# A routed expert layer behind attention: first expert's second weights and all biases requested ahead of the last scatter's wait

## The chip, the cores and the metric

The kernel runs on one core of a Trainium2 chip. The metric is the device time of one execution in microseconds (us), as the median of several runs.

## What is computed

The input x is (4, 32, 32, 384) in float32: four images of 1024 tokens with 384 channels. Cut to what matters, the reference is:

```
x = x + attention(ln(x))          # 12 heads, tokens grouped by argmax, then W_proj
t = t + gelu(ln(t) @ w_fc.T) @ w_proj.T
x = x + ratio_of_box_sums(ln(x))
# the routed layer, on all 4096 tokens
probs  = softmax(ln(t) @ gate_w + gate_b)          # 4 experts
masked = top-2 of probs, divided by its sum
h      = gelu(ln(t) @ w1[e] + b1[e])               # 384 -> 1536
y      = h @ w2[e] + b2[e]                         # 1536 -> 384
out    = t + sum over e of masked[e] * y
```

The change concerns only the step from the last image's routing to the first tile of the routed layer.

## The kernel before, in words

The program has one hand-written instruction order per engine, and semaphores between them. It goes image by image (b = 0 to 3) through attention, MLP and box sums. Beside the attention of image b, the tokens of image b-1 are routed: each token's row is written twice into xg_d in DRAM, once in the segment of each chosen expert. POOL does that in scatter(b) (line 784): it waits for moe_lo (the token rows split into float16 parts) and for routed (VectorE has the row numbers), issues 16 indirect DMAs (line 789), waits for scattered, all 16 landed, and increments rows_stored (line 792). Beside the images POOL also turns the expert weights into float16 pairs in w16_d (line 725).

The last image has no attention behind it. Its end goes as follows.

- VectorE normalises the tokens, ScalarE and POOL make the float16 parts (lines 989 and 818), TensorE makes the gate products (line 1309, counted in post_made), and VectorE routes (from line 1484). It increments routed (line 1558), then makes the table of tiles per expert (lines 1748 to 1759) and increments table_made.
- POOL runs scatter(3) (line 819). Behind it, it waits for table_made and x3_stored, asks for the biases b2s (line 824, four DMAs that write 768 KB together), reads two table values for the first expert (lines 827, 828), waits until the first expert's second weights are there (w2_loaded[0], line 832), and asks for the second expert's w1 and w2 (line 835, four DMAs of 1152 KB).
- ACT waits for table_made (line 1003), asks for the first expert's w1 (line 1008, two DMAs of 1152 KB), waits for rows_stored of the last scatter (line 1009), and asks for the first expert's w2 (line 1011, two DMAs of 1152 KB).
- SP waits for table_made and writes padding rows behind each expert's segment (line 651, four DMAs of 389 KB), waits until they have landed (padded, line 655) and then for rows_stored (line 656), reads two table values (lines 660, 661), and asks for the first tile (line 667), a transposing DMA of 256 token rows into tT. The rest of the rows (gates and token numbers) goes to meta (line 670).

The routed layer then runs over tiles of 256 tokens, 34 in all with these inputs, expert by expert. For a tile TensorE makes the hidden layer from tT and w1s (line 1330, 108 matmuls), ScalarE applies gelu (line 1019), VectorE splits into float16 parts (lines 1772, 1774), TensorE makes the output from them and w2s (line 1345, 72 matmuls), VectorE adds b2s and multiplies with the gate (lines 1784, 1788), and POOL adds the rows to out with an indirect DMA (line 841). tT has one buffer: the load of the next tile is asked for when the last hidden matmuls of a tile are done, beside its output matmuls. w1s and w2s have two buffers each: on entering expert e POOL asks for the weights of expert e+1.

In the views of the DMA, queue q0 carries what POOL asks for, q1 what SP asks for, and q10 what ACT asks for. ACT asks for nothing else in the whole program than the first expert's w1 and w2.

Of the kernel before, what the change touches and what calls it, by code (L numbers as in the profile page):

```python
# [13 lines left out]
B, HT, WD, C = 4, 32, 32, 384  # L14
# [41 lines left out]
OFF_SC = OFF_T3 + N_T  # L56
NP = OFF_Z + 1
# [123 lines left out]
def build(nc, x, W_qkv, W_proj, W_gp, c_fc_1, c_fc_2, c_proj_1, c_proj_2,  # L181
# [5 lines left out]
    with ExitStack() as ctx:  # L187
# [5 lines left out]
        def sem(name):  # L193
            return ctx.enter_context(nc.semaphore(name))
# [177 lines left out]
        post_made = sem("post_made")  # L372
# [44 lines left out]
        moe_lo = sem("moe_lo")  # L417
# [26 lines left out]
        rows_stored = sem("rows_stored")  # L444
        padded = sem("padded")
        table_made = sem("table_made")
# [228 lines left out]
        def _(pool):  # L675
# [41 lines left out]
            def wait_alone(semaphore, value, carrier=pool_carrier):  # L717

                pool.wait_ge(semaphore, value)
                pool.sem_inc(carrier, 1)  # L720
# [63 lines left out]
            def scatter(b):  # L784
                pool.wait_ge(moe_lo, b * 2 + 2)
                pool.wait_ge(routed, b + 1)
                for t in range(NT):
                    for k in range(2):
                        pool.indirect_dma_start(out=xg_d, out_offset=bass.IndirectOffsetOnAxis(ap=slots[:, t, k:k + 1], axis=0),  # L789
                                                in_=rout[:, t, :], in_offset=None).then_inc(scattered, 16)  # L790
                pool.wait_ge(scattered, (b + 1) * 2 * NT * 16)
                pool.sem_inc(rows_stored, 1)
# [22 lines left out]
            for hf in range(2):  # L815
                sl = slice(hf * (NT // 2), (hf + 1) * (NT // 2))
                pool.wait_ge(moe_hi, hf + 1)
                pool.tensor_tensor(t16[:, sl, C:2 * C], xn[:, sl, :], t16[:, sl, 0:C], ALU.subtract).then_inc(moe_lo, 1)
            scatter(B - 1)

            pool.wait_ge(table_made, 1)
            wait_alone(x3_stored, B * 16)
            for e in range(NE):
                pool.dma_start(b2s[:, e, :], b2[e].rearrange("(a c) -> a c", a=1).to_broadcast([P, C])
                               ).then_inc(b2_loaded, 16)
            for e in range(NE):
                first = pool.value_load(tbi[0:1, e:e + 1], min_val=0, max_val=NE * MT)
                end = pool.value_load(tbi[0:1, e + 1:e + 2], min_val=0, max_val=NE * MT)
                if e + 1 < NE:
                    if e == 0:  # L830

                        wait_alone(w2_loaded[0], 32)
                    for ws, loaded, k in ((w1s, w1_loaded, 0), (w2s, w2_loaded, 1)):
                        for j in range(2):
                            pool.dma_start(ws[(e + 1) % 2][j][:, :, :],
                                           w16_d[k, j, e + 1].rearrange("g p w -> p g w")
                                           ).then_inc(loaded[e + 1], 16)
                with pool.Fori(first, end) as i:
                    for s in range(2):
                        wait_alone(output_gated, i * 2 + (s + 1))  # L840
                        pool.indirect_dma_start(  # L841
                            out=out_tok, out_offset=bass.IndirectOffsetOnAxis(
                                ap=meta[:, :, :].bitcast(I32)[:, s, NE:NE + 1], axis=0),
                            in_=yo[:, s, :], in_offset=None, bounds_check=TOK - 1, oob_is_err=False,
                            compute_op=ALU.add).then_inc(added, 16)

                        wait_alone(added, i * 32 + (s + 1) * 16, addition_done)
# [3 lines left out]
        def _(act):  # L851
# [154 lines left out]
            act.wait_ge(chunk_stored, 2 * NE * WCH * 32)  # L1006
            for j in range(2):
                act.dma_start(w1s[0][j][:, :, :], w16_d[0, j, 0].rearrange("g p w -> p g w")).then_inc(w1_loaded[0], 16)
            act.wait_ge(rows_stored, B + 1)
            for j in range(2):  # L1010
                act.dma_start(w2s[0][j][:, :, :], w16_d[1, j, 0].rearrange("g p w -> p g w")).then_inc(w2_loaded[0], 16)
            for e in range(NE):
# [801 lines left out]
```

## Time and profile before

| | |
|---|---|
| median of 3 runs | 2376.36 us (2375.72 to 2379.01) |
| the profiled execution: its time, its span | 2376.45 us, 2374.7 us |
| TensorE matmul, weight load | 83%, 46% of the span |
| VectorE, ScalarE, POOL | 56%, 50%, 30% |
| mean granted clock of TensorE | 0.914 of full |

The span goes from the first to the last instruction; the execution's own time has 1.75 us around it. Shares of busy time are averages over stages: from about 1553 us on the program is the routed layer, and before that attention and the rest. In lists by time, a row gives the start, the busy time, the engine and line, what it writes and reads, and in brackets how long the engine had been idle and what ended it. An engine's name with a q (ACTq, SPq) is its instruction queue issuing a DMA; "to landing" is the time from that issue to the last byte.

### The profile page before, as it was taken

What the parts mean: (1) busy time and instruction counts of PE and PEld (TensorE: products, weight loads), DVE (VectorE), ACT (ScalarE), POOL (GpSimd) and SP (SyncE); (2) the same over time, 40 slices, a digit from 0 to 9 for tenths busy, and PEclk for the clock granted to TensorE, in tenths of its full rate; (3) what the DMA queues carried; (4) which work ended last, traced back from release to release, by engine and by line L of the source; (5) the groups of instructions that cost most, each with busy time, mean ns of one, the idle gap of its engine ahead of it and who ended that gap; (6) DMA issues with size and microseconds to landing.
All of it is one profiled execution on the core that took longest, in us unless ns stands there. A gap on an engine that the chain in (4) does not pass through costs nothing.

```text
span 2374.7 us, 38237 instructions
## 1 busy us (share of the span) xinstructions
PE 1962.7 (83%) x14330; PEld 1086.6 (46%) x14330; DVE 1338.8 (56%) x2616; ACT 1181.1 (50%) x2287; POOL 724.2 (30%) x1046
## 2 busy tenths in 40 slices
PE   5889867779967789966878568189999999999998
PEld 3323225323325323324421126167776777777775
DVE  5877765976765976745977437424343333333333
ACT  2699954679954689943589633112121222221211
POOL 1356011466511465610556413411111111111111
PEclk8799988789988789977799878589999999999999
DMA  5354200365410375320253200452223232221221
GB/s 177 120 151 152 65 25 1 107 181 179 138 32 1 108 173 187 114 64 1 75 139 116 93 14 1 156 153 31 37 45 96 33 89 55 33 33 29 33 34 21
DMA packets 195411, 195.52 MB, mean 82 GB/s; under 512 B 123910, under 2 KB 159306, under 8 KB 195290
## 3 DMA queue, kind: packets, MB, share of 16 engines
q1 hardware_dynamic: 169178, 111.19, 17.3%
q0 software_dynamic: 24512, 78.04, 12.3%
q10 hardware_dynamic: 1600, 4.72, 0.6%
q8 instruction: 71, 1.16, 0.2%
q14 instruction: 50, 0.41, 0.1%
HBM read 83.51 MB, written 88.36 MB: 72 GB/s over the span
## 4 chain that ended last, share of the span: by engine, by line
PE 49%; DVE 19%; DMA 9%; ACT 8%; POOL 8%; issue 5%; SPq 2%; POOLq 0%; DVEq 0%; ACTq 0%
PE ps L1330 17%; PE ps L1345 16%; ACT ps L893 4%; ACT E L901 3%; PE ps L1145 3%; DVE mn L1595 3%; DVE E L1723 3%; PE ps L1091 3%; POOL at L738 2%; DVE st L1355 2%; DMA at<-in_L_ffn_w_dram 2%; PE ps L1169 2%; PE ps L1156 2%; DMA w_d<-at 2%; POOL xg_d L789 2%
## 5 line engine op out<-in xcount | busy, mean ns | idle before, releaser
L1595 DVE TENSOR_REDUCE mn<-ps 128x1 f32<-128x1024 f32 x384 | 466.0, 1218 | 96.4 <-PE ps L1156 92.9
L1019 ACT ACTIVATE h<-ps,b1T 128x256 f32<-128x256 f32 x408 | 171.1, 470 | 664.4 <-PE ps L1330 664.4
L893 ACT ACTIVATE ps<-ps,mn 128x1024 f32<-128x1024 f32 x384 | 425.3, 1108 | 87.9 <-DVE mn L1595 87.6
L1330 PE MATMUL ps<-tT,w1s 128*128 128x256 f16 x3672 | 411.6, 275 | 47.8 <-DMA tT<-xg_d 47.8
L901 ACT ACTIVATE E<-ps 128x1024 f32<-128x1024 f32 x384 | 401.1, 1045 | 62.7 <-PE ps L1169 58.1
L1330 PEld LDWEIGHTS ps<-tT,w1s 128*128 128x128 f16 x3672 | 361.1, 98 | 96.6 <-DMA tT<-xg_d 48.7
L1345 PE MATMUL ps<-w2s,h 128*128 128x384 f16 x2448 | 403.4, 327 | 0.0
L1169 PE MATMUL ps<-qs,ks 119*128 119x512 f16 x768 | 252.0, 412 | 103.6 <-ACT E L901 72.4
L1156 PE MATMUL ps<-ks,qs 96*128 96x512 f16 x768 | 254.2, 417 | 90.3 <-ACT ps L893 68.0
L841 POOL DMA_INDIRECT out_dram<-yo,meta x68 | 106.0, 1560 | 689.1 <-DVE yo L1788 627.6
L1345 PEld LDWEIGHTS ps<-w2s,h 128*128 128x128 f16 x2448 | 239.2, 98 | 155.0
L1145 PE MATMUL ps<-E,vp 128*32 128x256 f32 x3072 | 240.6, 403 | 1.2 <-DVE vp L1605 1.1
L1772 DVE TENSOR_SCALAR h<-h 128x512 f16<-128x512 f32 x204 | 88.8, 435 | 243.0 <-ACT h L1019 243.0
L1784 DVE SCALAR_TENSOR_TENSOR yo<-ps,b2s 128x384 f32<-128x384 f32 x68 | 37.9, 558 | 291.1 <-PE ps L1345 291.1
L1169 PEld LDWEIGHTS ps<-qs,ks 119*128 119x128 f16 x768 | 56.2, 101 | 266.7 <-ACT E L901 186.4
L738 POOL TENSOR_SCALAR at<-at 128x192 f32<-128x192 f32 x192 | 132.9, 692 | 136.0 <-DMA at<-in_L_ffn_w_dram 122.7
L1156 PEld LDWEIGHTS ps<-ks,qs 96*128 96x128 f16 x768 | 47.6, 99 | 270.3 <-ACT ps L893 166.2
L1774 DVE SCALAR_TENSOR_TENSOR h<-h,h 128x512 f16<-128x512 f32 x204 | 141.2, 692 | 7.0
L1145 PEld LDWEIGHTS ps<-E,vp 128*32 128x32 f32 x3072 | 68.8, 111 | 155.8 <-issue 136.8
L1091 PE MATMUL ps<-xT,wqT 128*128 128x512 f16 x432 | 110.8, 391 | 2.5 <-DVE bandn L1424 1.6
L808 POOL TENSOR_TENSOR xn<-xb,c2b 128x384 f32<-128x384 f32 x32 | 31.8, 995 | 259.3 <-DVE xb L1673 259.3
L1295 PE MATMUL ps<-cbox,E 128*128 128x128 f32 x896 | 104.8, 276 | 0.0
(228 smaller groups left out, 2114.5 us busy)
## 6 DMA issues: line engine op xcount, KB each, us to landing
qk_d<-stg SPq DMA_DIRECT2D x72, 256.0 KB, 2.6
at<-in_L_ffn_w_dram POOLq DMA_DIRECT2D x24, 768.0 KB, 5.1
w_d<-at POOLq DMA_DIRECT2D x48, 384.0 KB, 3.2
qs<-qk_d SPq DMA_DIRECT2D x48, 192.0 KB, 2.7
ks<-qk_d SPq DMA_DIRECT2D x48, 192.0 KB, 3.0
w1s<-w_d POOLq DMA_DIRECT2D x6, 1152.0 KB, 7.1
w2s<-w_d POOLq DMA_DIRECT2D x6, 1152.0 KB, 12.4
xb<-in_x_dram SPq DMA_DIRECT2D x4, 1536.0 KB, 8.5
```

The lines of the kernel that those rows point to most:

```text
L738: pool.tensor_scalar(wc[:, sl], wc[:, sl], SW, None, ALU.mult).then_inc(chunk_scaled, 1)
L893: nc.scalar.activation(scratch, scratch, ACT.Exp, bias=mn[r % 2][:, k:k + 1], scale=-1.0, accum_out=rsum[r % 2][:, k:k + 1]).then_inc(exps ...
L901: nc.scalar.activation(E[:, t, :], p2_slot.rearrange("p a n -> p (a n)"), ACT.Exp, scale=-1.0, accum_out=csum[:, t:t + 1]).then_inc(probs, 1)
L1019: last = nc.scalar.activation(h32[:, o, :], bank(q % 3)[:, (o % 2) * TT:(o % 2 + 1) * TT], ACT.Gelu, bias=b1T[:, e * FO + o:e * FO + o + 1 ...
L1091: last = nc.tensor.matmul(dst, wqT[a][:, c, j * P:(j + 1) * P], xT[x_][:, c, hf * 512:(hf + 1) * 512], start=(m == 0), stop=(m == 3 * CC - 1))
L1145: last = nc.tensor.matmul(pv[32 * j:32 * j + 32, 0:N // 4], lhsT, rhs[:, j * (N // 4):(j + 1) * (N // 4)], start=start, stop=stop)
L1156: last = nc.tensor.matmul(p1_slots[g % 2][:, hf, :], qs[r % HB][0:3 * HD, k * P:(k + 1) * P], ks[r % HB][0:3 * HD, hf * 512:(hf + 1) * 512 ...
L1169: last = nc.tensor.matmul(p2_slot[:, hf, :], ks[p][0:k2, t * P:(t + 1) * P], qs[p][0:k2, hf * 512:(hf + 1) * 512], start=True, stop=True)
L1330: last = nc.tensor.matmul(bank(q % 3)[:, (o % 2) * TT:(o % 2 + 1) * TT], w1s[par][a][:, c, o * P:(o + 1) * P], tT[:, x_ * CC + c, :], star ...
L1345: last = nc.tensor.matmul(bank(4 + s)[:, 0:C], h16[a][:, o, sl], w2s[par][w_][:, g, r * C:(r + 1) * C], start=(o == 0 and m == 0), stop=(o ...
L1595: nc.vector.tensor_reduce(mn[r % 2][:, k:k + 1], p1_slots[g % 2].rearrange("p a n -> p (a n)"), axis=AX.X, op=ALU.min).then_inc(maxima, 1)
L1774: nc.vector.scalar_tensor_tensor(out=h16[1][:, hs, :], in0=h32[:, hs, :], scalar=SH, in1=h16[0][:, hs, :], op0=ALU.mult, op1=ALU.subtract) ...
```

## The change

POOL asks for the biases before it enters the last scatter, behind waits of its own: for moe_lo and post_made, which say that the readers of the memory in which b2s lies are done, and for x3_stored as before. ACT no longer waits for the last scatter before it asks for the first expert's w2; it waits for moe_lo instead. All waits of PE, VectorE and SP stay as they are.

```
@@ POOL
                 pool.tensor_tensor(t16[:, sl, C:2 * C], xn[:, sl, :], t16[:, sl, 0:C], ALU.subtract).then_inc(moe_lo, 1)
-            scatter(B - 1)
-
-            pool.wait_ge(table_made, 1)
+            pool.wait_ge(moe_lo, B * 2)
+            pool.wait_ge(post_made, (B - 1) * NP + OFF_SC + 1)
             wait_alone(x3_stored, B * 16)
             for e in range(NE):
                 pool.dma_start(b2s[:, e, :], b2[e].rearrange("(a c) -> a c", a=1).to_broadcast([P, C])
                                ).then_inc(b2_loaded, 16)
+            scatter(B - 1)
+
+            pool.wait_ge(table_made, 1)
             for e in range(NE):
@@ ACT
             for j in range(2):
                 act.dma_start(w1s[0][j][:, :, :], w16_d[0, j, 0].rearrange("g p w -> p g w")).then_inc(w1_loaded[0], 16)
-            act.wait_ge(rows_stored, B + 1)
+            act.wait_ge(moe_lo, B * 2)
             for j in range(2):
                 act.dma_start(w2s[0][j][:, :, :], w16_d[1, j, 0].rearrange("g p w -> p g w")).then_inc(w2_loaded[0], 16)
```

## Rows read from the trace of the kernel before

**Rows 1.** The chain that ended last, 1440 to 1565 us: start us, us, what.
```profile
1534.61 5.73 DMA xg_d<-rout,slots
1542.32 11.03 DMA tT<-xg_d
```

**Rows 2.** The same chain, 1560 to 1760 us: who is on it.
```profile
by line: PE ps L1330 51.1%; PE ps L1345 48.9%
```

**Rows 3.** Instructions in order of time, 1509.5 to 1575 us: start us, us, engine, line.
```profile
1515.60 0.74 DVE L1756 TENSOR_TENSOR tb<-tb,tiles 128x1 f32<-128x1 f32 x4
...
1516.78 0.97 ACTq L1008 DMA_DIRECT2D w1s<-w_d  x2
...
1517.78 3.92 SPq L651 DMA_DIRECT2D xg_d<-padrow  x4
...
1540.40 0.91 ACTq L1011 DMA_DIRECT2D w2s<-w_d  x2
1541.06 2.22 POOL L824 DMA_DIRECT2D b2s<-in_L_ffn_b_dram  x4 [5.50 <-DMA xg_d<-rout,slots]
1542.32 6.88 SPq L667 DMA_TRANSPOSE tT<-xg_d  x1
...
1552.84 1.51 POOL L835 DMA_DIRECT2D w1s<-w_d  x2 [9.55 <-DMA w2s<-w_d]
...
1553.39 14.51 PE L1330 MATMUL ps<-tT,w1s 128*128 128x256 f16 x108 [42.27 <-DMA tT<-xg_d]
```

**Rows 4.** The same view, 1500 to 1507 us.
```profile
1503.33 3.00 POOL L818 TENSOR_TENSOR rout<-xn,rout 128x1536 f16<-128x1536 f32 x1 [2.48 <-ACT rout L989]
...
1505.25 1.12 DVE L1503 TENSOR_TENSOR sc<-sc,red 128x32 f32<-128x32 f32 x1
```

**Rows 5.** POOL alone behind an earlier image's scatter, 550 to 557 us.
```profile
555.96 0.59 POOL L729 DMA_DIRECT2D at<-in_L_ffn_w_dram  x1 [2.78 <-DMA xg_d<-rout,slots]
```

**Rows 6.** DMA queues, 1523 to 1529 us: packets, MB, share of 16 engines.
```profile
q0 software_dynamic: 293, 0.92, 43.8%
q10 hardware_dynamic: 293, 0.90, 38.6%
q1 hardware_dynamic: 293, 0.43, 21.6%
```

**Rows 7.** DMA queues, 1530 to 1540 us.
```profile
q0 software_dynamic: 596, 1.81, 55.9%
q1 hardware_dynamic: 732, 1.06, 33.7%
q10 hardware_dynamic: 39, 0.08, 2.0%
```

**Rows 8.** L1011, the first expert's w2: ACT's queue, 1541 to 1554 us; issue to landing.
```profile
q10 hardware_dynamic: 800, 2.36, 53.0%
...
DMA to landing us min/median/max: 5.7/8.6/11.4
```

**Rows 9.** SP's queue beside POOL's weights, 1956 to 1960 us.
```profile
q1 hardware_dynamic: 266, 0.07, 7.5%
```

**Rows 10.** Undisturbed tile load of 1568.19: its first 0.85 us, the whole, issue to landing.
```profile
q1 hardware_dynamic: 452, 0.12, 78.0%
...
q1 hardware_dynamic: 1568, 0.39, 38.1%
...
tT<-xg_d SPq DMA_TRANSPOSE x1, 3.7
```

**Rows 11.** All 34 tile loads, L667: issue to landing.
```profile
DMA to landing us min/median/max: 3.5/3.7/15.9
```

**Rows 12.** Change from the second to the third expert, in order of time.
```profile
1947.38 1.63 POOL L835 DMA_DIRECT2D w1s<-w_d  x2 [4.46 <-issue]
...
1951.39 8.07 SPq L667 DMA_TRANSPOSE tT<-xg_d  x1
...
1963.76 8.47 PE L1330 MATMUL ps<-tT,w1s 128*128 128x256 f16 x76 [0.95 <-DMA tT<-xg_d]
```

More of the change, by code:

```diff
@@ L818, in _ @@
                 pool.tensor_tensor(t16[:, sl, C:2 * C], xn[:, sl, :], t16[:, sl, 0:C], ALU.subtract).then_inc(moe_lo, 1)
-            scatter(B - 1)
-            pool.wait_ge(table_made, 1)
+            pool.wait_ge(moe_lo, B * 2)
+            pool.wait_ge(post_made, (B - 1) * NP + OFF_SC + 1)
             wait_alone(x3_stored, B * 16)
@@ L825, in _ @@
                                ).then_inc(b2_loaded, 16)
+            scatter(B - 1)
+            pool.wait_ge(table_made, 1)
             for e in range(NE):
@@ L1008, in _ @@
                 act.dma_start(w1s[0][j][:, :, :], w16_d[0, j, 0].rearrange("g p w -> p g w")).then_inc(w1_loaded[0], 16)
-            act.wait_ge(rows_stored, B + 1)
+            act.wait_ge(moe_lo, B * 2)
             for j in range(2):
```

## The prediction

> **What bounds the kernel now.** I read the chain that ended last first, in time order. Before the routed layer it runs through the last scatter: the last of 16 indirect DMAs is issued at 1534.61 and its data takes 5.73 us (to 1540.34), then the first tile load is issued at 1542.32 and takes 11.03 us (to 1553.35) [rows 1]. From TensorE's first hidden matmul at 1553.39 [rows 3] the chain is TensorE alone, hidden and output matmuls half and half [rows 2]. So the change is worth what it does to that start at 1553.39, and nothing else: every microsecond there moves the end by one.
>
> Then the list in time order around the start shows who asks for what [rows 3]. ACT asks for w1 at 1516.78, SP for the padding from 1517.78. When the scatter is done, ACT asks for w2 at 1540.40, POOL for the biases at 1541.06, and SP for the tile at 1542.32, behind both. An undisturbed tile load lands after 3.7 us [rows 10]; the first took 11.03. The 7.3 us between are what the change can go for. POOL's next 4.7 MB, the second expert's weights, follow at 1552.84, just before the tile has landed, held back by the wait for w2 (9.55 us idle) [rows 3].
>
> Last the DMA queues. Before 1540 the engines are not free either: from 1523 to 1529 the shares of the three queues sum to 104%, and each moved exactly 293 packets [rows 6]. They take turns, packet by packet, 48.8 per us each.
>
> **The change, part by part.**
>
> *Biases (four DMAs of POOL, 2.22 us of issue, 0.79 MB).* They move from 1541.06 to the end of POOL's last split, 1503.33 + 3.00 = 1506.3 [rows 3, 4]. Behind them POOL waits for the row numbers, which come just ahead of 1515.6, so the issue is covered by 6 us of idle POOL, and the data by DMA engines that nothing uses until 1516.78 [rows 3]. The gate products are past by 1506.3, as VectorE is already working on the scores [rows 4]; the store behind x3_stored is asked for when the last variances are made, ahead of all of that, and 6 us of slack stand behind it. Cost 0; if VectorE's routing beside it were slowed, that would sit on the chain. One VectorE operation beside POOL's split took 1.12 us [rows 4], but four beside a DMA issue of POOL took 0.74 together [rows 3]. I go by the nearest row, the DMA issue: 0, with 2.2 us (the whole issue) as the other bound. The Trainium skill ("SBUF — State Buffer", on the shared port pair) says that a VectorE instruction with two SBUF inputs fully blocks against a GpSimd instruction that reads SBUF. The 1.12 us row looks like that; by the rule, a DMA issue that holds the port would cost routing up to the 2.2 us, and the 0.74 us row speaks against it.
>
> *w2 (two DMAs of ACT, 0.91 us of issue).* ACT must still pass table_made first, so the request does not go in front of the scatter but right behind w1: 1516.78 + 0.97 = 1517.8 instead of 1540.4 [rows 3]. Its new wait, moe_lo, is over by then. w1 is not hurt: w2 stands behind it in the same queue, which takes its turns anyway. What pays is the scatter and the padding. At 1530 q0 (scatter) has 596 packets left, q1 (padding) 732, and q10 39 of w1 [rows 7]; w2 adds 800 [rows 8], so 839. At 48.8 per us each, q0 is done after 12.2 us, at 1542.2. q1 has 136 left and q10 243; two queues at 0.37 MB per us, the rate of rows 6, and 4.5 KB per pair (3.07 + 1.46) give 83 pairs per us: padding done at 1543.8, w2 0.9 us later, 1544.7. From the last data to the semaphore I allow 0.8 us (an estimate: q0's 596 packets end inside the window to 1540, and ACT goes on at 1540.40). So scatter 1543.0, padding 1544.6, w2 1545.5. Bounds for the scatter's delay, which I take as 2.6 us: 0 (if it keeps its share) and 6.9 us (w2's 53.0% of 13 us of all engines [rows 8], if it pays for all). That contention moves a scatter at all is in the trace: an earlier image's last scatter was waited for 2.78 us where this one was for 5.50 [rows 3, 5].
>
> *SP.* It waits for the padding, now later than the scatter, then as before reads two table values: 1542.32 - 1540.34 = 2.0 us. Tile asked for at 1546.6 (before 1542.32).
>
> *POOL.* This is the part that decides. Behind the scatter it has no bias requests left; it reads two table values (about SP's 2.0 us, an estimate), so it is ready at 1545.0, and the wait for w2, which held it for 9.55 us, is over at 1545.5. From landing to request it took 0.6 us (1540.8, the second w2 request, + 11.4 = 1552.2 to 1552.84 [rows 3, 8]). So the second expert's weights are asked for at 1546.1, some 0.5 us ahead of the tile, instead of 10.5 us behind it. What that does is seen at a change of experts [rows 12]: POOL asked at 1947.38, the tile was asked for at 1951.39, and TensorE got it at 1963.76, 16.4 us behind POOL's request. There SP's queue moved 266 packets in 4 us [rows 9], one turn for each of POOL's large packets, where alone it moves 452 in its first 0.85 us [rows 10]. A tile load has 1568 packets [rows 10]; 1568 / 66.5 is more than the weights last, so a caught load ends when the weights do. Here it has a head start of about a third of its packets, but at one packet a turn the rest still outlasts most of the weights; I take 1 to 1.5 us off the 16.4, so 15.0. TensorE starts at 1546.1 + 15.0 = 1561.1. Ends for this load: 3.7 us (undisturbed) and 15.9 us, the longest of all 34 [rows 11]; I forecast 14.5.
>
> *Sum.* 1561.1 - 1553.39 = +7.7 us: the biases 0, the padding's later end +4.3 (1546.6 - 1542.32), the tile load +3.4 (14.5 instead of 11.03). The profiled execution's own time is 2376.45 us, 0.1 above the median of 2376.36, so I forecast 2384.0.
>
> **The rivals.**
>
> *The tile gets through (about the same).* POOL's and SP's requests are half a microsecond apart, and the order rests on small terms. If w2 ends more than 1.3 us behind the padding rather than 0.9, or the padding ends ahead of the scatter (then SP and POOL both have 2.0 us to go), POOL asks last, and the tile load is over before large packets come. Then TensorE starts at 1546.6 + 3.7 = 1550.3, or -3.1 us: 2373.3. A load partly caught, with 300 packets left over, ends 300 / 66.5 = 4.5 us later: 2378. For it: the terms are within their errors. Against it: equal turns leave w2 only 0.9 us longer than the padding.
>
> *The move is a wash.* The scatter pays all 6.9 us of w2, the tile load gets its 7.3 us back: 2376. The Trainium skill ("DMA: Bandwidth & Descriptors", Issuing engines are not separate DMA queues) says that all issuing engines' DMAs run on the same 16 engines and interleave, so asking earlier buys only what was idle. The trace agrees as far as the full shares of rows 6 go; what was idle is about 2 us around 1541.
>
> *Clearly faster.* Scatter and padding keep their ends, the tile is asked for at 1542.3, takes turns with w2's tail to 1544.7 and is in by about 1547: -6.4 us, 2370. It needs the turns of rows 6 not to hold, which is why it gets little.
>
> *Worse than the forecast.* The padding ends 2 us later still, and the load takes the full 15.9 us: 1548.6 + 15.9 = 1564.5, +11.1 us, 2387.6.
>
> **How the numbers follow.** A measurement of this kernel can tell about 0.2%, 4.75 us, from no change. Slower by more than that needs a start behind 1558.1: the forecast and the worse case, 0.40 and 0.08, together 0.48. Within it: the tile gets through or is partly caught 0.33, the wash 0.10, together 0.43. Faster: 0.09. The forecast's own range is 2381 to 2388. The other sign holds nearly as much, so the range reaches down to the case in which the tile gets through, 2372.5, and up to 2388.5; the clearly faster case is left out. The likeliest case gives 2384.0.
>
> **What would show it.** Right: ACT's w2 request at about 1517.8; the bias requests at about 1506.4 with VectorE's routing unchanged at 1515.6; three queues taking equal turns past 1530 and all engines full to about 1545; the padding's end, not the scatter's, as SP's last wait; POOL's L835 ahead of SP's L667; a first tile load of 12 us or more with its packets moving after POOL's weights. Wrong: L835 behind L667 and a tile load near 4 us, which is the first rival; a tile request still near 1542, which would mean that w2 does not take turns from the scatter; or a start of TensorE earlier than 1548.6. Behind TensorE's start nothing should change, tile by tile.

## The result, and the profile after

The changed kernel is slower: 2393.49 us in the median of 4 runs (2386.33 to 2398.88), against 2377.69 us for the kernel before (4 runs), ratio 1.0064, interval 1.0035 to 1.0093. Forecast were 2384.0 us and a range from 2372.5 to 2388.5, so the measured time lies above the range. The profiled execution took 2386.33 us with a span of 2384.5 us, 9.8 us more than the span before.

First the chain that ended last, kernel after, from 1500 us on (start us, us, what). Lines from POOL's second wait on have moved down by 2 in this kernel: 1332 is 1330 of before, 837 is 835, 1013 is 1011; the bias requests are line 823 instead of 824. In the kernels of the experiments with one wait more on POOL they move by 3.

```profile
1524.06 21.90 DMA xg_d<-padrow
...
1547.84 15.85 DMA tT<-xg_d
1563.74 14.27 PE ps L1332 x108
```

The last scatter is gone from the chain [rows 1]. In its place stands the padding that SP writes, and behind it a first tile load of 15.85 us instead of 11.03. Who asked for what, in the list by time of the same kernel:

```profile
1509.33 2.25 POOL L823 DMA_DIRECT2D b2s<-in_L_ffn_b_dram  x4 [0.65 <-POOL rout L818]
...
1517.85 1.06 POOL L789 DMA_INDIRECT xg_d<-rout,slots  x1 [6.27 <-DVE slots L1560]
...
1520.15 1.45 ACTq L1013 DMA_DIRECT2D w2s<-w_d  x2
1520.20 4.23 SPq L651 DMA_DIRECT2D xg_d<-padrow  x4
...
1547.53 1.62 POOL L837 DMA_DIRECT2D w1s<-w_d  x2 [9.59 <-DMA w2s<-w_d]
1547.84 7.58 SPq L667 DMA_TRANSPOSE tT<-xg_d  x1
```

In the kernel before, POOL's weights came 10.5 us behind the tile load [rows 3]; here they come 0.31 us ahead of it. The DMA queues (packets, MB, share of the 16 engines) show what follows. In this kernel from 1533 to 1539 us:

```profile
q0 software_dynamic: 323, 1.01, 41.9%
q10 hardware_dynamic: 324, 0.98, 40.4%
q1 hardware_dynamic: 323, 0.48, 21.3%
```

These are the equal turns of [rows 6], now going on with w2 where w1 had been done [rows 7]. The tile load was asked for at 1547.84, but its queue moved 2 packets before 1551, 3.2 us later, while POOL's weights were moving; the undisturbed load of 1568.19 in the kernel before [rows 10] had its first packets at 1569.5, after 1.3 us. From 1550 to 1551 us:

```profile
q0 software_dynamic: 57, 0.35, 94.4%
q1 hardware_dynamic: 2, 0.00, 0.2%
```

Then from 1551 to 1561 us, beside the tile load:

```profile
q0 software_dynamic: 675, 3.85, 95.8%
q1 hardware_dynamic: 663, 0.17, 7.4%
```

The transposing load gets one small packet for each of the large ones. From 1562 to 1564 us, when the weights have drained:

```profile
q1 hardware_dynamic: 1097, 0.21, 65.5%
q0 software_dynamic: 14, 0.02, 2.6%
```

It does the rest (and the small meta load) at once. The tile load ended when POOL's weights did: q0 had 14 packets left at 1562.

**Where the time went.** I count from the first row DMA of the last scatter (line 789) to TensorE's first hidden matmul, since what is ahead of that is the same program in both. Before: 1553.39 - 1515.48 = 37.9 us. After: 1563.74 - 1517.85 = 45.9 us. So 8.0 of the 9.8 us lie in this stage. The first row DMA itself came 2.4 us later, and the layer behind it took 0.5 us less; of this more in the last two experiments.

### The profile page after: what moved, and what is told of

The parts are those of the page before. It is cut to its first block, busy times and chain, and to the rows that moved or that the text cites. A ratio compares the mean times of both kernels' runs of the same rounds, so it can differ in the third digit from the quotient of the medians.

```text
span 2384.5 us, 38238 instructions
## 1 busy us (share of the span) xinstructions
PE 1968.2 (83%) x14330; PEld 1089.7 (46%) x14330; DVE 1340.6 (56%) x2616; ACT 1181.9 (50%) x2287; POOL 725.2 (30%) x1046
## 4 chain that ended last, share of the span: by engine, by line
PE 49%; DVE 19%; DMA 10%; ACT 9%; POOL 7%; issue 5%; SPq 1%; POOLq 0%; DVEq 0%; ACTq 0%
PE ps L1332 17%; PE ps L1347 16%; ACT ps L895 4%; ACT E L903 4%; PE ps L1147 3%; DVE mn L1597 3%; DVE E L1725 3%; PE ps L1093 3%; DMA at<-in_L_ffn_w_dram 2%; POOL at L738 2%; DVE st L1357 2%; PE ps L1171 2%; PE ps L1158 2%; DMA tT<-xg_d 2%; DMA w_d<-at 2%
## 5 line engine op out<-in xcount | busy, mean ns | idle before, releaser
L843 POOL DMA_INDIRECT out_dram<-yo,meta x68 | 106.1, 1560 | 704.2 <-DVE yo L1790 622.2
L1786 DVE SCALAR_TENSOR_TENSOR yo<-ps,b2s 128x384 f32<-128x384 f32 x68 | 37.9, 558 | 291.1 <-PE ps L1347 291.1
```

## The experiments

Each trace has its numbers in the table at the end of this section.

**The change once more.** Three of its four runs lay 7 to 13 us above the profiled one, so it was run again, unedited.

> The changed kernel once more. Caught theory: TensorE starts about 16 us behind POOL's L837, with L837 0 to 1 us ahead of the tile load; start about 10 us later than in the kernel before, time about 2386. A second theory, needed because three of four runs were 7 to 12 us above the profiled one: something beside the first tile load varies from run to run; then this profile's start or a later stage differs from the first profile's by several us.

Measured: 2399.42 us (6 runs) against 2381.23 us (27 runs of the kernel before, 2369.61 to 2391.57), ratio 1.0070, interval 1.0048 to 1.0091. In its trace POOL's weights are asked for 0.6 us ahead of the tile load, which takes 17.3 us; the stage is 46.8 us. The mechanism is the same. But the first row DMA comes at 1532.8 us, 15 us later than in the first profile of this kernel and 17 us later than before, and what lies ahead of it (attention above all) the change doesn't touch. The layer behind TensorE's start took 825.7 us, against 820.8 in the first profile. So the second theory holds too: something other than the first tile load varies from run to run.

**Biases alone.** ACT's wait goes back:

```
-            act.wait_ge(moe_lo, B * 2)
+            act.wait_ge(rows_stored, B + 1)
```

> Biases early, w2 as before behind the scatter. Caught theory: POOL still waits for w2, so the tile load shares only with w2, without 0.79 MB of biases: it lands in about 8.5 to 9.5 us instead of 11.0, start 1.5 to 2.5 us earlier than before, 2374 to 2375. If the early bias requests slow VectorE's routing: slower than before by up to 2.2 us.

Measured: 2381.96 us against 2381.23, ratio 1.0001 (0.9985 to 1.0017), no difference that the runs can tell. The stage took 33.7 us, 4.2 less than before; expected were 1.5 to 2.5. These 4.2 us of the trace don't show in the medians. The list by time:

```profile
1540.97 0.91 ACTq L1013 DMA_DIRECT2D w2s<-w_d  x2
...
1542.88 3.84 SPq L667 DMA_TRANSPOSE tT<-xg_d  x1
...
1550.13 1.62 POOL L837 DMA_DIRECT2D w1s<-w_d  x2 [12.93 <-DMA w2s<-w_d]
...
1550.86 1.46 PE L1332 MATMUL ps<-tT,w1s 128*128 128x256 f16 x6 [38.09 <-DMA tT<-xg_d]
```

The wait for w2 still holds POOL's weights back by 7 us behind the tile load, which takes 8.0 us beside w2 alone. So the early biases cost the stage nothing; that routing would be slowed by their issue falls. The kernel after shows the same directly: from the end of POOL's last split to the first row DMA it is 9.2 us (1508.68 to 1517.85), as before (1506.33 to 1515.48). Its VectorE, beside POOL's four bias requests (1509.33 to 1511.58):

```profile
1509.47 0.19 DVE L1510 TENSOR_TENSOR prob<-sc,red 128x32 f32<-128x32 f32 x1
...
1509.92 0.19 DVE L1481 TENSOR_TENSOR oh<-prob,red 128x32 f32<-128x32 f32 x1
...
1510.82 0.19 DVE L1514 SCALAR_TENSOR_TENSOR sc<-oh,prob 128x32 f32<-128x32 f32 x1
```

Each takes 0.19 us with two operands from SBUF, as elsewhere. Beside POOL's split one took 1.12 us [rows 4].

**w2 alone.** The kernel before, with only ACT's wait changed:

```
-            act.wait_ge(rows_stored, B + 1)
+            act.wait_ge(moe_lo, B * 2)
```

> w2 early, biases as before between the scatter and POOL's weights. Caught theory: the four bias requests (2.2 us) put POOL's weights about 2 us behind the tile load, which has to share with 0.79 MB of biases at most: padding ends 4 us later than before, tile load 5 to 6.5 us, start 0 to 2 us earlier than before, about 2375. Rival, that w2's turns in the scatter are the loss: as slow as the whole change, 2386 or more.

Measured: 2390.57 us, ratio 1.0039 (1.0018 to 1.0059): slower, against my expectation. The order was as expected, the cost not:

```profile
1551.86 2.22 POOL L824 DMA_DIRECT2D b2s<-in_L_ffn_b_dram  x4 [7.69 <-DMA xg_d<-rout,slots]
1554.43 2.94 SPq L667 DMA_TRANSPOSE tT<-xg_d  x1
1555.15 1.51 POOL L835 DMA_DIRECT2D w1s<-w_d  x2 [1.07 <-issue]
...
1578.62 1.68 PE L1330 MATMUL ps<-tT,w1s 128*128 128x256 f16 x7 [58.85 <-DMA tT<-xg_d]
```

POOL's weights came 0.7 us behind the tile load, and the load took 24.2 us, longer than any other seen. The DMA queues of this kernel from 1559 to 1567 us:

```profile
q1 hardware_dynamic: 485, 0.12, 97.2%
q0 software_dynamic: 101, 0.58, 27.5%
```

In 8 us the two queues moved 0.70 MB together, where the kernel after moved 4.02 MB in 10 us. The load was in mid-course (595 packets from 1557 to 1559) when the weights came in. The turns were not equal here, 485 packets against 101. Worked out from the shares, a packet of the load took about 0.26 us (97.2% of 16 engines for 8 us, by 485), against 0.02 us beside the weights in the kernel after (7.4% for 10 us, by 663): the load's own packets had become slow. A second trace was taken to see if that is a rule.

> e2_w2_only a second time, for its trace: there POOL's weights were asked for 0.7 us behind the tile load, which took 24.1 us. If a tile load met in mid-course by the weights always slows both, 20 us or more again; if it was chance, 5 to 16 us.

Here the weights came 1.2 us behind the tile load, which took 10.7 us; the stage was 40.1 us instead of 54.5. Neither load is the 5 to 6.5 us expected. The load's queue at full rate, from 1556 to 1557 us of this trace:

```profile
q1 hardware_dynamic: 707, 0.18, 106.8%
```

By 1559 it had moved some 1500 packets, nearly the whole load, and yet the load landed at 1563.2. So 1.2 us of lead is not enough to be through, and what a caught load lost in these two traces, against 3.7 us undisturbed, was 7 and 20 us. Why both queues moved so little in the first trace is not settled.

**The change with the next weights held back.** One wait more, on POOL:

```
                         wait_alone(w2_loaded[0], 32)
+                        wait_alone(tile_loaded, 16)
```

> The whole change, but POOL waits for the first tile before it asks for the second expert's weights. Caught theory: tile load 3.7 to 4.5 us, the padding's later end stays (tile asked for 3.3 us later than before); start about 4 us earlier than before, 2372 to 2373. Rival, that w2's turns in the scatter are the loss: still several us slower than before.

This is the one that tells the theories apart: w2 takes its turns in scatter and padding as in the changed kernel, and only POOL's weights are taken from beside the tile load. Measured in the trace:

```profile
1548.51 1.52 SPq L667 DMA_TRANSPOSE tT<-xg_d  x1
...
1552.33 3.83 PE L1333 MATMUL ps<-tT,w1s 128*128 128x256 f16 x20 [38.29 <-DMA tT<-xg_d]
1552.89 1.62 POOL L838 DMA_DIRECT2D w1s<-w_d  x2 [14.43 <-DMA tT<-xg_d]
```

The tile load takes 3.8 us. The tile is asked for 30.1 us after the first row DMA, as in the kernel after (30.0), and the stage is 33.9 us, 4.0 less than before and 12 less than after. The rival, that w2's turns are the loss, falls: they cost 3.3 us (30.1 against 26.8), while the caught tile load is 12 us longer than this one. In the 8.0 us of the whole change, 3.2 are the later request and 4.9 the longer load, 15.9 instead of 11.0; the load of the kernel before had its own company, w2 and the biases. The time was 2380.84 us, ratio 1.0000 (0.9978 to 1.0022): against the kernel before the 4 us of the trace don't show in 12 runs that spread over 19 us, against the changed kernel of the same chip (2399.42, 6 runs) the medians lie 18.6 us apart, of which the stage accounts for 12.

**w2 behind the tile.** As above, and ACT asks for w2 when the first tile is there:

```
-            act.wait_ge(moe_lo, B * 2)
+            act.wait_ge(tile_loaded, 16)
```

> As e3_gated, and ACT asks for w2 only when the first tile is there. Counted from the first row DMA of the last scatter to TensorE's first hidden matmul: 37.9 us before, 33.9 in e3_gated. Caught theory plus equal turns: the padding and the scatter end as in the kernel before (tile asked for 26.8 us after that first DMA instead of 30.1) and the tile load takes 3.7 us: 30.6 us, 7 us less than before. Rival, that the padding is late for another reason than w2's turns: still 30 to the tile load, 34 in all.

```profile
1539.63 1.52 SPq L667 DMA_TRANSPOSE tT<-xg_d  x1
...
1543.49 0.91 ACTq L1014 DMA_DIRECT2D w2s<-w_d  x2
1543.52 12.70 PE L1333 MATMUL ps<-tT,w1s 128*128 128x256 f16 x99 [33.88 <-DMA tT<-xg_d]
1552.99 1.62 POOL L838 DMA_DIRECT2D w1s<-w_d  x2 [18.91 <-DMA w2s<-w_d]
```

The first row DMA was at 1514.0: the tile is asked for after 25.6 us and TensorE starts after 29.5, 8.4 us less than before; expected were 26.8 and 30.6. Scatter and padding, for whose ends SP waits, are done as early as in the kernel before, which shows that w2's turns had moved them. The second tile load, now beside POOL's weights, cost TensorE 0.5 us. Time 2375.18 us against 2384.18 (23 runs), ratio 0.9962 (0.9941 to 0.9983): faster than both kernels.

**w1 and w2 in idle time.** As the kernel with the next weights held back, and ACT asks for both in front of its wait for the table, once its exponentials of the gate scores are done:

```
             gate_exp(B - 1)
 
+            act.wait_ge(x3_stored, B * 16)
+            act.wait_ge(chunk_stored, 2 * NE * WCH * 32)
+            act.wait_ge(moe_lo, B * 2)
+            act.wait_ge(post_made, (B - 1) * NP + OFF_SC + 1)
+            for j in range(2):
+                act.dma_start(w1s[0][j][:, :, :], w16_d[0, j, 0].rearrange("g p w -> p g w")).then_inc(w1_loaded[0], 16)
+            for j in range(2):
+                act.dma_start(w2s[0][j][:, :, :], w16_d[1, j, 0].rearrange("g p w -> p g w")).then_inc(w2_loaded[0], 16)
             act.wait_ge(table_made, 1)
```

The waits and requests for w1 and w2 that stood behind the wait for the table are taken out (not shown).

> As e3_gated, but ACT asks for w1 and w2 in the idle DMA time before the last scatter, once the gate scores are through, not behind the table. Equal turns: padding and scatter share with w2 for some 5 us at most, the tile is asked for 24 to 26.5 us after the first row DMA, lands in 3.7: 28 to 30.5 us to TensorE's start, against 37.9 before. If w1 and w2 hold the scatter's first DMAs back by their lead (5 us and more at the start of a queue): 31 to 34.

The tile was asked for 24.2 us after the first row DMA, near the lower end of the 24 to 26.5 expected of equal turns, and the stage took 28.1 us, 9.8 less than before. Time 2374.48 us, ratio 0.9964 (0.9947 to 0.9981). It is the shortest stage, and in whole runs the same as the last one.

**The changed kernel, more traces.**

> The changed kernel a third time, for its trace. Caught theory: L837 0 to 1 us ahead of L667, tile load 15 to 18 us, 46 to 47 us from the first row DMA to TensorE's start.

> The changed kernel. The stage took 45.6 to 46.8 us in three traces, 8 to 9 more than before, while its median is 15 to 18 us above. If the stage varies (as it did with the w2-only kernel, 40.1 and 54.5): a trace with 50 us or more. If it is always 46, the rest of the difference comes from elsewhere, and the median moves towards 9 us as runs are added.

> The changed kernel, for a fifth trace. Steady stage: 45 to 47 us. A varying stage: 50 us or more in this trace or the one of e10_again.

The stage took 45.6, 46.2 and 45.8 us (the first of these runs 2390.19 us in all); with the first two traces, 45.6 to 46.8 in five. POOL's weights were ahead of the tile load in every one, by 0.3 to 0.6 us. The median of the 20 runs of the last two was 2391.5 us against 2381.9 (19 runs), ratios 1.0034 (1.0010 to 1.0058) and 1.0045 (1.0023 to 1.0068). So it is the second branch of the expectation: the stage is steady, and the difference moved to 9.6 us as runs were added.

**The kernel before, more traces.**

> The kernel before, for a second trace: the stage from the first row DMA of the last scatter to TensorE's start was 37.9 us. If that stage is steady and the images vary: 36 to 39 us again, with the stages ahead of it spread by up to 15 us.

> The kernel before, for a third trace. Steady stage: 36 to 39 us again. If the stage varies in this kernel too, 41 us or more would show here.

The stage took 37.9 and 36.7 us. The first row DMA came at 1524.5 and 1520.3, against 1515.5 in the trace shown first.

All traces, us; counted from the first row DMA of the last scatter unless said:

| kernel | first row DMA | tile asked for | POOL's weights behind the tile's request | tile load | TensorE's start |
|---|---|---|---|---|---|
| before (3 traces) | 1515.5, 1524.5, 1520.3 | 26.8, 26.2, 25.7 | +10.5, +11.0, +10.4 | 11.0, 11.7, 11.0 | 37.9, 37.9, 36.7 |
| after (5) | 1517.9, 1532.8, 1521.8, 1523.7, 1518.7 | 30.0, 29.5, 29.2, 29.5, 29.9 | -0.3, -0.6, -0.6, -0.3, -0.6 | 15.9, 17.3, 16.4, 16.7, 15.8 | 45.9, 46.8, 45.6, 46.2, 45.8 |
| biases alone | 1517.1 | 25.7 | +7.3 | 8.0 | 33.7 |
| w2 alone (2) | 1524.1, 1523.1 | 30.3, 29.4 | +0.7, +1.2 | 24.2, 10.7 | 54.5, 40.1 |
| next weights held back | 1518.4 | 30.1 | +4.4 | 3.8 | 33.9 |
| and w2 behind the tile | 1514.0 | 25.6 | +13.4 | 3.9 | 29.5 |
| held back, w1 and w2 in idle time | 1518.5 | 24.2 | +4.5 | 3.9 | 28.1 |

The tile load is counted from its request to TensorE's start, which lies within 0.1 us behind its landing.

## Why the prediction was right in its mechanism and wrong in its range

**The biases at nothing:** right. VectorE's operations stayed at 0.19 us, and with the biases alone the stage got shorter.

**w2 behind w1 and not in front of the scatter:** right, 1.0 us behind w1's request.

**Equal turns, and the padding as the last wait:** right, with a term a little too large. Forecast was a tile request 31.1 us after the first row DMA (1546.6 - 1515.5), measured were 29.2 to 30.0; w2 landed 29.0 us after it in the profiled run (1520.66 + 26.2), forecast 30.0.

**POOL asks 0.5 us ahead of the tile:** right, 0.3 to 0.6 in five traces. I had called the order a matter of small terms, and put 0.33 on the other; it never turned.

**The tile load of 14.5 us:** a term too small, 15.8 to 17.3. From 16.4 us behind POOL's request [rows 12] I had taken 1.4 off for a head start of a third of the packets; measured were 16.2 to 17.8 behind it. The queues show no such start: in the profiled run the load had moved 2 packets before 1551, 3.2 us behind its request, 663 in the next 10 us at equal turns, and most of the rest when the weights were drained; in the other four traces it moved none in its first 2.8 to 4.0 us.

**The sum of 7.7 us:** the stage got 8.0 us longer in the profiled execution and 8.6 in the means of five and three traces (46.1 and 37.5). That it came so close is in part luck: its terms were +4.3 and +3.4, measured were +3.2 and +4.9, and the two errors nearly cancel.

**What failed is the last step, from the sum to the time and the range.** I put the stage's cost on the one profiled execution and took the three runs shown (2375.72 to 2379.01) for the kernel's spread. They lay at its fast end. The kernel before took 2369.61 to 2392.85 us in 73 runs, with a median of 2382.0, and the bound of 0.2% that I named, 4.75 us, is smaller than that by far. Where the spread comes from is seen in the traces: the first row DMA came between 1514.0 and 1532.8 us, in kernels whose instructions are the same up to shortly ahead of it. Added up over all sessions, 31 runs of the changed kernel have a median of 2393.4, 11.4 us above those 73; 9.6 in the largest session, 16 to 18 in the two small ones. By these medians the forecast of 2384.0 was 9.4 us too low: 5.6 from where it started (2376.36 instead of 2382.0), and 3.7 from what was added (7.6 instead of 11.4), 0.9 of it in the stage. The upper bound of 2388.5 came from the same start and failed with it. I had also written that nothing changes behind TensorE's start. Of the 2 or 3 us beyond the stage, the layer behind it may hold some: from TensorE's start to the end it took 820.4 to 821.3 us in the kernel before, and 820.5 to 825.7 in the changed one, the two long ones with 3.6 and 4.5 us of waiting for a tile at the change to the third expert instead of 0.5 to 1.0. That this belongs to the change is not shown; two of five against none of three can be chance.

## What to carry to other kernels

A wait can protect more than the data it names. The wait of ACT for the scatter had kept w2 from scatter and padding, and through w2's late landing it kept POOL's 4.7 MB from the first tile; to take it away cost 3.2 us in the first place and 4.9 in the second, where a tile load with nothing beside it would have saved 7. When a transfer is moved ahead, list what is released by its landing, and where a small transfer is what an engine waits for, hold the large ones back until it has landed: one wait on POOL turned +8 us of the stage into -4, and with w2 behind the tile too into -8.4. And before a range is given, ask how the stages that are not changed vary: three runs close together are no measure of it.

## What the runs showed of the hardware

- Three queues on the same engines took turns packet by packet whatever the packets' size: 323, 324 and 323 packets in 6 us, of 3.1, 3.0 and 1.5 KB. A load of 256-byte packets among packets of 5.7 KB so gets 0.17 MB in 10 us, where alone all its 1568 packets moved between 1.3 and 3.7 us behind its request. The Trainium skill ("DMA: Bandwidth & Descriptors", Queues, rings and completion order) says that each engine goes round between the queue rows with work, a packet at a time; the counts agree.
- A transfer asked for while another queue fills the engines can start late. In the five traces of the changed kernel the tile load's queue moved at most 2 packets in the first 2.8 to 4.0 us, while POOL's weights were moving; the undisturbed load had its first after 1.3 us. In the kernel before, the load of 1779.60, asked for 3.4 us behind POOL's weights, had no packet before 1783.
- A transposing load met in mid-course by large packets can slow both queues: 0.70 MB in 8 us in one trace, about a fifth of the rate in the kernel after. In a second trace of the same kernel the load took 10.7 us instead of 24.2. The cause is open, and it was not tried with a load of another kind.
- The attention stages of one and the same program end up to 9 us apart in the three traces of the kernel before, and 19 us apart over all kernels, on one core with a mean granted clock of 0.906 to 0.916. I had expected 0.2% for the whole kernel. The time goes with that clock: of the 31 runs of the changed kernel the ten at 0.905 to 0.907 took 2399.3 us in the mean, the seven at 0.911 to 0.913 took 2388.8. Which of the two brings the other is not shown.
